# Attention over 64 units: the scores of two heads issued together at even steps

**Trace summary.** How to read it: one execution, slowest core, us unless ns; L and a number is a source line. 1 busy time by engine, 2 the same in 40 slices (tenths; PEclk the granted TensorE clock), 3 DMA queues, 4 the chain that set the end, 5 groups by cost and what they waited for, 6 DMA issues and landing times. The chain is left out here.

```text
span 5500.7 us, 130953 instructions
## 1 busy us (share of the span) xinstructions
PE 5047.9 (92%) x38469; PEld 4716.7 (86%) x38469; DVE 3649.4 (66%) x10523; ACT 3243.0 (59%) x9089; POOL 1200.9 (22%) x964
## 2 busy tenths in 40 slices
PE   6999999999998778999997799999997979999999
PEld 5888888888888767888887699999997979898898
DVE  4666766666665655666666478787786655656555
ACT  4666666666665443444443477777774446666665
POOL 2444444444443001222210022222220000000000
PEclk8999999999999888999998899999998999999999
DMA  4344444334443212222212232222221111111111
GB/s 123 108 112 112 114 111 111 110 110 115 111 115 89 88 38 75 66 65 65 68 52 61 55 94 72 74 75 73 75 72 34 40 49 43 41 44 42 41 44 31
DMA packets 350401, 414.68 MB, mean 75 GB/s; under 512 B 111942, under 2 KB 320960, under 8 KB 350272
## 3 DMA queue, kind: packets, MB, share of 16 engines
q1 hardware_dynamic: 348272, 408.78, 27.1%
q10 hardware_dynamic: 2000, 4.26, 0.2%
HBM read 234.19 MB, written 127.56 MB: 66 GB/s over the span
## 5 line engine op out<-in xcount | busy, mean ns | idle before, releaser
L470 PE MATMUL a_ps<-a_values,a_probsT 121*100 121x64 f32 (+2 forms) x10240 | 1181.0, 245 | 92.7 <-DVE a_probsT L674 72.6
L470 PEld LDWEIGHTS a_ps<-a_values,a_probsT 121*100 121x100 f32 (+1 forms) x10240 | 1097.0, 168 | 186.6 <-DVE a_probsT L674 103.9
L800 ACT ACTIVATE a_scores<-a_scores,a_expbias 100x361 f32<-100x361 f32 (+1 forms) x2048 | 1115.3, 546 | 175.9 <-DVE a_expbias L667 93.7
L455 PE MATMUL a_ps<-w_ident,a_scores 100*121 100x100 f32 (+1 forms) x5120 | 858.4, 265 | 7.4 <-ACT a_scores L800 4.6
L455 PEld LDWEIGHTS a_ps<-w_ident,a_scores 100*121 100x121 f32 (+1 forms) x5120 | 776.7, 185 | 37.6 <-ACT a_scores L800 21.7
L653 DVE CUSTOM_DVE_ANT_0 a_scores<-a_ps,a_mask 100x361 f32<-100x361 f32 x1024 | 543.6, 531 | 251.5 <-PE a_ps L439 201.8
L989 POOL TENSOR_TENSOR a_src_lo<-a_src,a_src_hi 128x724 fp32r<-128x724 f32 (+1 forms) x128 | 192.4, 1503 | 2001.5 <-ACT a_src_hi L905 1996.7
L961 POOL TENSOR_TENSOR a_scores<-a_scores,w_cmask 100x722 f32<-100x722 f32 x256 | 411.0, 1605 | 922.5 <-DMA a_scores<-relpos_skew 914.1
L911 ACT COPY a_probsT<-a_ps 121x300 f32<-121x300 f32 (+1 forms) x1024 | 374.8, 366 | 384.1 <-PE a_ps L455 379.9
L674 DVE COPY a_probsT<-a_ps 121x300 f32<-121x300 f32 (+1 forms) x1024 | 422.7, 413 | 192.2 <-PE a_ps L455 191.9
L653 DVE CUSTOM_DVE_ANT_0 a_scores<-a_ps,a_scores 100x361 f32<-100x361 f32 x512 | 272.7, 533 | 226.5 <-PE a_ps L418 213.0
(11 more groups left out here) (249 smaller groups left out, 12303.9 us busy)
## 6 DMA issues: line engine op xcount, KB each, us to landing
relpos_skew<-a_relpos SPq DMA_DIRECT2D x256, 359.4 KB
a_scores<-relpos_skew SPq DMA_DIRECT2D x256, 282.0 KB
a_src<-in_ctxT SPq DMA_DIRECT2D x96, 361.0 KB, 3.2
a_rope_swapped<-a_rope_raw SPq DMA_DIRECT2D x512, 50.0 KB
a_ctx_v<-in_ctxT SPq DMA_DIRECT2D x64, 361.0 KB, 3.0
a_rope_kswapped<-a_rope_kraw SPq DMA_DIRECT2D x256, 50.0 KB
a_rope_kswapped<-a_rope_kraw SPq DMA_DIRECT2D x256, 45.1 KB
attn_out<-a_yout SPq DMA_DIRECT2D x96, 100.0 KB
```

Source lines behind the costliest of these rows:

```text
L455: mm = pe.transpose(ptb[i % 2][0:cn, t * T:(t + 1) * T], S[wpar][:, i, c0:c0 + cn], W["ident"][0:T, 0:T])
L470: mm = pe.matmul(out, PT[i % 2][0:cn, t * T:(t + 1) * T], v, start=(t == 0), stop=(t == last))
L800: act.activation(s, s, ACT.Exp, bias=nb[wpar][:, i:i + 1], scale=1.0, accum_out=sums[wpar][:, i:i + 1]).then_inc(probs.sem, 1)
```

**Timings so far.**

| | before |
|---|---|
| time, median of 3 runs | 5509.88 us (5501.13 to 5515.5) |
| profiled execution, its own time | 5502.5 us |
| its span | 5500.7 us |
| granted TensorE clock, mean | 0.967 |
| PE busy | 5047.9 us (92%) |
| DVE busy | 3649.4 us (66%) |
| ACT busy | 3243.0 us (59%) |
| GpSimd busy | 1200.9 us (22%) |

**Computes.**

```python
# third
q = _apply_rope(q, cos_q, sin_q)
k = _apply_rope(k, cos_k, sin_k)
k = jnp.repeat(k, groups, axis=1)
v = jnp.repeat(v, groups, axis=1)
scores = jnp.einsum('bhqd,bhkd->bhqk', q, k) / math.sqrt(HD)
scores = scores + attention_mask
probs = jax.nn.softmax(scores, axis=-1)
attn = jnp.einsum('bhqk,bhkd->bhqd', probs, v)
# fourth
scores = jnp.einsum('bshd,bkhd->bhsk', q, k) * scale
attn = jax.nn.softmax(scores, axis=-1)
o = jnp.einsum('bhsk,bkhd->bshd', attn, v).reshape(B, S, D_MODEL)
```

**Patch.** In the third and fourth attention (n is 2 or 3) PE issues at each even step the scores of head i and then those of head i+1, and at odd steps none. The waits in `scores` are as they were. The other two attentions and the other engines' lists are unchanged.

```diff
             for i in range(UH):
                 if runs(W_A, u):
-                    scores(u, par, i)
+                    for h in (range(i, i + 2 - 2 * (i % 2)) if n >= 2 else (i,)):
+                        scores(u, par, h)
                 products(u, j, par, i, 0)
                 if runs(W_W, u):
                     transposes(u, par, i)
```

**Predicted.** PE was taken to set the pace in the third and fourth attention. From 5510 us, 21 and 11 us of added waits less 8 us saved gave 5534 us; predicted 5533 us, range 5508 to 5553.

**After the run.** Run time went up by 1.7%.

The kernel with the change takes 5601.15 us, median of 4 runs (5594.92 to 5604.89), against 5508.33 us for the kernel before in the same comparison: ratio 1.0173, 95% interval 1.0158 to 1.0188. It is 93 us slower; 25 us were forecast.

A forecast was written before the change was run, and what follows sets the result against it.

The forecast's parts named there:

- The delay of the query projection by the second head's scores and the chain behind it: Fourth attention, unit start: projection and chain to head 0's copy start 0.33 us later, lengthening PE's wait; 64 x 0.33 = 21 us.
- The third attention, where half of a possible 0.33 us a unit was counted: Third attention: PE reaches the product as head 0's copy ends, so delay stalls it up to 0.33 us; 64 x 0.17 = 11 us.
- the sum: Whole kernel: 5510 + 21 (fourth attention) + 11 (third attention) - 8 (cheaper first scores matmuls) = 5534 us.
- The 8 us to be saved at the first scores matmul of a pair: Both attentions: pairing drops four first matmuls per unit, each 0.06 us longer; weight loads and exposed transposes limit this to 8 us.
- the copies of the transposed probabilities at the other even steps would stay covered by PE's work: Even heads' copies elsewhere have 0.83 us of PE work over them instead of 1.17, which still just holds.
- The strongest way to the other side: Both attentions: 0.06 us saved in full in seven pairs, chains keep slack; 27 us go, about 5485 us; faster by over 0.3%: 0.13.

**Why the prediction was right in its direction and wrong in its size.**

The main cause of the measured outcome: with the second head's scores ahead of it, the query projection starts later, PE's wait for the copy of head 0's transposed probabilities grows from a median of 1.08 to one of 1.38 us over the 62 waits of the fourth attention, and with the longer wait the granted clock of TensorE falls to 1.2 GHz so often that the fourth spends 140 us at it instead of 31. Waits and clock together take 78.5 us there; the third attention adds 16.0 us by the same delay. With the second head's scores moved behind the projection, and everything else of the change kept, the kernel took 5500.8 us against 5508.6 us, which shows the late projection as the cause. That a longer wait brings the clock down is shown in an unpaired kernel, where it alone was lengthened, to 1.35 us, and the lower clock rose from 31 to 109 us; what sets how far it comes down is not shown.

Point by point:

- The delay of the query projection by the second head's scores and the chain behind it, 21 us of added waits in the fourth: right. The waits grew from 61.9 to 83.0 us, 21.1 us.
- The third attention, where half of a possible 0.33 us a unit was counted, 11 us: the wait was sized right, 0.18 us a unit as the mean of 0.10 and 0.26 us in turn, about 11 us. But the attention took 16.0 us more. The product behind the wait takes 0.55 us to the next matmul instead of 0.47, and the key projection's first matmul, which no longer stands behind another fp32r matmul, 0.25 instead of 0.17; the sum had neither. Together these would be 10 us, and cheaper second heads and shorter waits for ScalarE's copies (5.3 against 10.1 us) give part back. No run separates these parts.
- The 8 us to be saved at the first scores matmul of a pair: not there in the changed kernel. In the fourth the second head's first matmul is 0.06 to 0.07 us cheaper, and the transposes of the odd step, which now follow products, take 0.38 us to the next product instead of 0.30. With the pairs kept and the projection on time the fourth took 1000.1 us against 999.3 before, with 24 and 31 us of it at the lower clock, so its units got no shorter.
- That the copies of the transposed probabilities at the other even steps would stay covered by PE's work: right. In the fourth of the changed kernel PE's only wait in the waits view is the one for head 0's copy.
- The sum held no term for the clock, and this is the step that failed: it left the clock out without a reason. The prediction priced a longer wait at its own length. The same wait made in the unpaired kernel, by one more DVE operation ahead of the copy, took 109 us at the lower clock for 1.35 us of wait and 253 us for 1.38, and the kernel 5551.2 and 5615.5 us. The wait's own 21 us are a quarter of what the fourth lost; the other 57 us came with 109 us more at the lower clock, 0.53 us for each.
- A sign of it stood in the trace before the change: over 900 us the fourth had a granted clock of 0.98 where the third, in which PE has no such wait once a unit, had 1.00. The clock already fell nine times in the fourth, though each time about 10 us after a wait of about 1.08 us and not right behind it.
- The strongest way to the other side, 27 us gained from cheaper first matmuls, has no support: pairing with the projection on time left both attentions within 1 us of before, and the kernel 8 us faster, 0.15%.

The Trainium skill, in the page "TensorE: Matmul & The Clock Gate", section "HAM oscillation — how this bites in real kernels", describes a kernel whose TensorE is throttled anew at each pass of its loop because of the idle time between, and puts the cost at half of the time at the lower clock. This case's traces agree that idle time that comes back in each pass brings the clock down. They differ in its length: the waits described there are DMA waits of about 3 to 5 us, and here repeated waits of 1.38 us were enough, with 41 falls in 62 units. In size they nearly agree: 0.53 us lost per us at the lower clock in the changed kernel, (78.5 - 21.1) / 109; with one more DVE operation of 225 columns it is (111.7 - 62 x 0.30) / 222 = 0.42, less than half, and the profile does not show what makes the difference.

**What to carry to other kernels.**

Moving PE work ahead of a projection whose result comes back to PE through other engines delays that whole round trip; put extra work behind the projection instead, where it covers the trip. Where PE already stands idle once in each unit and its granted clock is a little under 1 in that stage, more idle time can cost several times its length, as the 21 us of waits did here, so look at the clock of the stage before pricing a wait. A wait whose price is disputed can be made alone, by one harmless operation in the chain behind it.

**What the runs showed of the hardware that was not expected.**

- The clock's response to a repeated wait looks steep. In the unpaired kernel 0.03 us more of wait a unit (1.35 to 1.38) took the time at the lower clock from 109 to 253 us, and the kernel from 5551 to 5616 us; the two ran on different chips, on which the kernel before differs by 1.4 us.
- At nearly the same wait, 1.38 and 1.39 us, the time at the lower clock was 140 us with all scores paired and 242 us with only the first pair. The wait alone doesn't set it, and no run here tells what else does. A longer wait also makes the unit longer, and no run tells the two apart.
- The lower clock, once granted, can outlast the wait by far. With the first pair alone eight stretches of about 20 us begin 1 to 2 us behind a waited product; in one of them PE was busy for 18.00 of 18 us and the granted clock was 0.50 throughout.
